# Causal mask of attention row scores: from a masked maximum on VectorE to a bf16 matmul into PSUM

### What is the reference?

```python
scores = jnp.einsum('bthd,bshd->bhts', q, k)
mask = jnp.tril(jnp.ones((T, T), dtype=scores.dtype))
scores = scores * mask                    # masked scores are 0, not minus infinity
attn = jax.nn.softmax(scores / T ** 0.5, axis=-1)
out = jnp.einsum('bhts,bshd->bthd', attn, v).reshape(B, T, H * Dh)
return out @ Wo
```

### What does the change do?

A tile `above` holds 0 on and below the diagonal and the lowest number above it, a tile `identb2` the identity in bf16. After each head's row scores of a unit that reaches the diagonal, TensorE adds `above` to the diagonal square by a matmul with `identb2` as weights, in the same accumulation. VectorE then takes one plain maximum per unit, over two heads at once where the unit holds two. The 0 of the masked scores comes in by a clamp in `row_maxima`, one more small instruction per half; the last row of the sequence is not clamped.

```diff
--- before.py
+++ after.py
@@ -801,7 +801,10 @@
             mx = sb("mx", [P, SHORT, GH], F32)
             mx2 = sb("mx2", [P, SHORT, GH, 2], F32)
             both = sb("both", [P, SHORT, GH], F32)
-            lower = sb("lower", [P, HALF], BF16)
+            above = sb("above", [P, P], BF16)
+            identb2 = sb("identb2", [P, P], BF16)
+            floor = sb("floor", [P, SHORT, GH], F32)
+            clamped = sb("clamped", [P, SHORT, GH], F32)
             nbias = sb("nbias", [P, SHORT, NPART, GH], F32R)
             cT = sb("cT", [NPART * GH, HALF], F32R)
             pick = sb("pick", [NPART * GH, P], F32)
@@ -925,25 +928,31 @@
             def _(pool):
                 pool.memset(e0[:], 1.0).then_inc(ones_set, 1)
                 pool.memset(ones[:], 1.0).then_inc(table_done, 1)
-                pool.memset(lower[:], 1.0).then_inc(table_self, 1)
+                pool.memset(above[:], 0.0).then_inc(table_self, 1)
+                pool.memset(floor[:], 0.0).then_inc(table_self, 1)
+                pool.tensor_copy(identb2[:], ident[:]).then_inc(table_done, 1)
                 pool.memset(behind[:], 1.0).then_inc(table_self, 1)
                 pool.memset(pick[:], 0.0).then_inc(table_self, 1)
                 pool.iota(total[0][:].bitcast(I32), pattern=[[-1, HALF]], base=T - 1, channel_multiplier=0).then_inc(table_self, 1)
                 pool.iota(total[1][:].bitcast(I32), pattern=[[-1, HALF]], base=HALF - 1, channel_multiplier=0).then_inc(table_self, 1)
                 pool.memset(vbehind[:, T:T + 1], 0.0).then_inc(table_self, 1)
-                pool.wait_ge(table_self, 6)
+                pool.wait_ge(table_self, 7)
                 for half in range(2):
                     pool.tensor_copy(count[:, half * HALF:(half + 1) * HALF], total[half][:].bitcast(I32)).then_inc(table_done, 1)
                 pool.affine_select(out=behind[:], in_=behind[:], compare_op=ALU.is_ge, fill=0.0, base=0,
                                    pattern=[[-1, P]], channel_multiplier=1).then_inc(table_done, 1)
-                pool.affine_select(out=lower[:, HALF - P:HALF], in_=lower[:, HALF - P:HALF], compare_op=ALU.is_ge, fill=0.0, base=0,
+                pool.affine_select(out=above[:], in_=above[:], compare_op=ALU.is_ge, fill=LOWEST, base=0,
                                    pattern=[[-1, P]], channel_multiplier=1).then_inc(table_done, 1)
+
+
+                pool.affine_select(out=floor[:, SHORT - 1, :], in_=floor[:, SHORT - 1, :], compare_op=ALU.not_equal, fill=LOWEST, base=1 - P,
+                                   pattern=[[0, GH]], channel_multiplier=1).then_inc(table_done, 1)
                 for z in range(NPART):
                     pool.affine_select(out=pick[:].rearrange("r (h d) -> r h d", h=GH), in_=pick[:].rearrange("r (h d) -> r h d", h=GH),
                                        compare_op=ALU.not_equal, fill=1.0, base=z * GH, pattern=[[1, GH], [0, DH]], channel_multiplier=-1).then_inc(table_self, 1)
-                    pool.wait_ge(table_self, 7 + z)
+                    pool.wait_ge(table_self, 8 + z)
                 pool.tensor_scalar(pick_r[:], pick[:], 1.0, None, ALU.mult).then_inc(table_done, 1)
-                pool.wait_ge(table_done, 6)
+                pool.wait_ge(table_done, 8)
 
                 def masked(n, blk):
                     pool.wait_ge(exp_done, NST * n + GH * (blk + 1))
@@ -992,14 +1001,18 @@
                               qstack[n % 2][0:ROWS, h, half * HALF + at:(half + 1) * HALF], start=True, stop=True).then_inc(st_done, 1)
 
                 def row_scores(m, u):
-                    i, heads, first, width, _, _ = UNITS[u]
+                    i, heads, first, width, valid, diagonal = UNITS[u]
                     if u in (0, EARLY):
                         for loaded in (q_loaded, k_loaded):
                             pe.wait_ge(loaded[m % 2][u // EARLY], (m // 2 + 1) * 3 * DMA)
                     wait(pe, unit_read, NU * m + u - 1)
                     for a, h in enumerate(heads):
                         ins = pe.matmul(ps_s[u % 2][:, a * width:(a + 1) * width], qstack[m % 2][0:STACK_K, h, i * P:(i + 1) * P],
-                                        kstack[m % 2][0:STACK_K, h, first:first + width], start=True, stop=True)
+                                        kstack[m % 2][0:STACK_K, h, first:first + width], start=True, stop=not diagonal)
+                        if diagonal:
+
+                            at = a * width + valid - P
+                            ins = pe.matmul(ps_s[u % 2][:, at:at + P], identb2[:], above[:], start=False, stop=True)
                     ins.then_inc(s_done, 1)
 
                 def products(at, sums):
@@ -1041,7 +1054,7 @@
                             ins = pe.matmul(ps_misc[:, t * P:(t + 1) * P], v_sb[(n + 1) % 2][:, half * SHORT + t, :], behind[:], start=True, stop=True)
                     ins.then_inc(misc_done, 1)
 
-                pe.wait_ge(table_done, 6)
+                pe.wait_ge(table_done, 8)
                 pe.wait_ge(ones_done, 2 * GH)
 
                 for n in range(-1, STEPS):
@@ -1092,7 +1105,7 @@
                             elif half == 0:
                                 act.wait_ge(misc_read, misc_no(n, ("behind", 1)) + 1)
                             elif n < 0:
-                                act.wait_ge(table_done, 6)
+                                act.wait_ge(table_done, 8)
                             ins = act.activation(vbehind[:, tile * P:(tile + 1) * P], ps_misc[:, t * P:(t + 1) * P], ACT.Identity,
                                                  bias=vbehind[:, (tile + 1) * P:(tile + 1) * P + 1])
                             if t:
@@ -1120,32 +1133,30 @@
                     for h in range(GH):
                         dve.tensor_copy(kstack[s][MAX_ROW:ROWS, h, :].rearrange("p (a t) -> p a t", a=2),
                                         e0[MAX_ROW:ROWS, :].unsqueeze(1).broadcast_to([NPART, 2, HALF])).then_inc(ones_done, 1)
-                dve.wait_ge(table_done, 6)
+                dve.wait_ge(table_done, 8)
 
                 def maximum(m, u):
                     i, heads, first, width, valid, diagonal = UNITS[u]
                     dve.wait_ge(s_done, NU * m + u + 1)
                     s = ps_s[u % 2][:].rearrange("p (a w) -> p a w", a=len(heads))
-                    for a, h in enumerate(heads):
-                        to = mx[:, i, h:h + 1] if i < SHORT else mx2[:, i - SHORT, h, first // HALF:first // HALF + 1]
-                        row = s[:, a, 0:valid]
-                        if diagonal:
-
-                            ins = dve.tensor_tensor_reduce(row, row, lower[:, HALF - valid:HALF], 1.0, 0.0 if i < QT - 1 else LOWEST,
-                                                           ALU.mult, ALU.max, accum_out=to)
-                        else:
-                            ins = dve.tensor_reduce(to, row, AX_X, ALU.max)
-                    ins.then_inc(unit_read, 1)
+                    at = slice(heads[0], heads[-1] + 1)
+                    to = mx[:, i, at] if i < SHORT else mx2[:, i - SHORT, at, first // HALF]
+                    dve.tensor_reduce(to, s[:, :, 0:valid], AX_X, ALU.max).then_inc(unit_read, 1)
 
                 def row_maxima(m, half):
 
-                    own = Count(nmax_self, 3 * m + half)
+                    own = Count(nmax_self, 5 * m + 2 * half)
                     dve.wait_ge(unit_read, NU * m + (NU if half else EARLY))
                     top = mx
                     if half:
                         own(dve.tensor_tensor(both[:], mx2[:, :, :, 0], mx2[:, :, :, 1], ALU.max))
                         dve.wait_ge(nmax_self, own.upto())
                         top = both
+                        own(dve.tensor_tensor(clamped[:], top[:], floor[:], ALU.max))
+                    else:
+                        own(dve.tensor_scalar(clamped[:], top[:], 0.0, None, ALU.max))
+                    dve.wait_ge(nmax_self, own.upto())
+                    top = clamped
                     if half or m:
                         dve.wait_ge(misc_done, misc_no(m - 1, ("max", 1 - half)) + 1)
                     own(dve.tensor_scalar(nbias[:, :, 0, :], top[:], -1.0, None, ALU.mult))
```

### What did one profiled run look like?

One profiled execution on the slowest core, in us unless ns is written; L12 is line 12 of the kernel. 1 busy time (PEld: TensorE's weight loads), 2 busy tenths in 40 slices (PEclk: granted clock), 3 DMA queues, 4 the chain that ended last, 5 costly groups with the idle time before them and its releaser, 6 DMA issues. The chain is left out here.

```text
span 2044.8 us, 30296 instructions
## 1 busy us (share of the span) xinstructions
PE 1835.7 (90%) x9562; PEld 1186.4 (58%) x9562; DVE 1224.4 (60%) x2616; ACT 910.4 (45%) x1774; POOL 797.1 (39%) x716
## 2 busy tenths in 40 slices
PE   7999998799999999999999779888888889798886
PEld 6787877444444444444444357666666667576765
DVE  6556674767777777776777164546364545455563
ACT  2232332155555555555555444434353434444454
POOL 3100000222333232233333246656565555565665
PEclk9899999599999999999999889998999989998998
DMA  7464555634444444444442230100102020202000
GB/s 272 169 224 162 216 197 208 133 89 109 98 112 104 98 98 98 100 108 92 91 91 60 76 87 11 44 25 7 63 1 67 1 70 1 68 1 63 5 22 21
DMA packets 133916, 182.07 MB, mean 89 GB/s; under 512 B 12386, under 2 KB 62562, under 8 KB 133230
## 3 DMA queue, kind: packets, MB, share of 16 engines
q1 hardware_dynamic: 133742, 179.96, 31.5%
HBM read 109.13 MB, written 70.27 MB: 88 GB/s over the span
## 5 line engine op out<-in xcount | busy, mean ns | idle before, releaser
L1111 ACT ACTIVATE probsT<-ps_st 128x512 f32<-128x512 f32 (+3 forms) x768 | 349.4, 488 | 332.8 <-PE ps_st L991 327.0
L1517 PE MATMUL bank<-h_part,guT 128*128 128x512 f32 x1408 | 400.5, 407 | 25.8 <-ACT acc L1605 11.1
L1729 DVE SCALAR_TENSOR_TENSOR acc<-bank,gsc,acc 128x512 f32<-128x512 f32 x352 | 263.7, 749 | 261.7 <-ACT acc L1605 183.0
L1001 PE MATMUL ps_s<-kstack,qstack 96*128 96x512 f32 (+1 forms) x768 | 310.1, 437 | 26.6 <-DMA kstack<-k_hi 13.3
L1517 PEld LDWEIGHTS bank<-h_part,guT 128*128 128x128 f32 x1408 | 268.6, 194 | 108.7 <-ACT acc L1605 18.4
L1526 PE MATMUL ps_y<-dnT,act_part 128*128 128x512 f32 x1056 | 311.2, 408 | 20.8 <-POOL act_part L1440 10.6
L1134 DVE CUSTOM_DVE_ANT_0 ps_s<-ps_s,lower 128x384 f32<-128x384 f32 (+3 forms) x512 | 245.1, 510 | 134.9 <-PE ps_s L1001 129.6
L1447 POOL TENSOR_TENSOR acc<-acc,second 128x512 f32<-128x512 f32 x176 | 231.3, 1320 | 209.2 <-DVE acc L1729 208.0
L1001 PEld LDWEIGHTS ps_s<-kstack,qstack 96*128 96x128 f32 x768 | 142.9, 197 | 279.7 <-DVE mx L1134 110.2
L991 PE MATMUL ps_st<-qstack,kstack 98*128 98x512 f32 (+2 forms) x768 | 261.7, 361 | 0.0
L951 POOL TENSOR_SCALAR_AFFINE_SELECT probsT<-probsT 128x512 f32<-128x512 f32 x128 | 81.2, 634 | 433.9 <-ACT probsT L1111 433.9
(11 more groups left out here) (133 smaller groups left out, 1987.6 us busy)
## 6 DMA issues: line engine op xcount, KB each, us to landing
qstack<-q_hi SPq DMA_DIRECT2D x64, 256.0 KB, 4.3
kstack<-k_hi SPq DMA_DIRECT2D x64, 256.0 KB, 5.9
xh<-in_L_attn_x_dram SPq DMA_DIRECT2D x32, 256.0 KB, 4.1
q_hi<-qk_out SPq DMA_DIRECT2D x32, 256.0 KB, 2.1
q_lo<-qk_out SPq DMA_DIRECT2D x32, 256.0 KB, 2.5
k_hi<-qk_out SPq DMA_DIRECT2D x32, 256.0 KB, 2.0
k_lo<-qk_out SPq DMA_DIRECT2D x32, 256.0 KB, 2.3
v_rows<-v_out SPq DMA_DIRECT2D x32, 256.0 KB, 2.0
```

The costliest lines, as they stand in the source:

```text
L1001: ins = pe.matmul(ps_s[u % 2][:, a * width:(a + 1) * width], qstack[m % 2][0:STACK_K, h, i * P:(i + 1) * P], kstack[m % 2][0:STACK_K, h, f ...
L1111: act.activation(probsT[blk % RING][:, h, at:HALF], ps_st[u % RING][:, at:HALF], ACT.Exp).then_inc(exp_done, 1)
L1517: ins = pe.matmul(span.bank(unit)[:], guT[:, g, o:o + P], h_part[y][:, g, :], start=(y == 0), stop=(y == 1))
L1729: dve.scalar_tensor_tensor(out=a, in0=span.bank(unit)[:], scalar=gsc[:, o:o + 1], in1=a, op0=ALU.mult, op1=ALU.add).then_inc(dve_freed, 1)
```

### What were the times without the change?

| what | value |
|---|---|
| profiled execution | 2046.56 us, span 2044.8 us, mean granted TensorE clock 0.955 |
| TensorE matmul / VectorE / ScalarE / GpSimd busy | 90% / 60% / 45% / 39% of the span |
| row-score matmul, all (L1001) | 310.1 us, x768, mean 437 ns |
| masked maximum, all shapes (L1134) | 245.1 us, x512, mean 510 ns |
| plain maximum 128x512 (L1137) | 170.2 us, x256, mean 685 ns |

### Did it help?

Change in run time: +2.6%.

The changed kernel takes 2096.36 us, median of four runs (2093.51 to 2105.37), against 2045.93 us for the kernel before with the runs of the same session: a ratio of 1.0255, 95% interval 1.023 to 1.0281, some 50 us slower. The profiled execution has a span of 2091.8 us, where the one of before had 2044.8 us.

The account below looks back on a forecast made before the run. The prediction took TensorE to bound the attention stage: masks add 53 to 75 us, about 15 us of stalls and 4 us of lead-in come off, so plus 30 to 55 us; it predicted 2080 us, range 2040 to 2115.

Parts of the forecast that it names:

- TensorE paces the attention steps: Attention stage: TensorE sets the pace; VectorE often waits for its 48 row-score matmuls a step, 100.1 us at the masked maxima.
- the 3 to 4 us estimated: Maxima in each attention step: VectorE saves 3 to 4 us, of which at most 1 us is on the path.
- a 128-column mask costs 0.11 to 0.16 us: Mask matmuls on TensorE: each square costs about 0.11 us for its weight load, up to 0.16 with the change of type.
- about 15 us of stalls would be absorbed or shortened: Attention stage: about 15 us of stalls are absorbed or shortened, set against the cost of the masks.
- the lead-in gives about 4 us back: Lead-in, with TensorE on row scores only and VectorE slower: the maxima's saving comes off in full, about 4 us once.
- The forecast of plus 30 to 55 us: Whole kernel: masks cost more than stalls and lead-in give back, so 30 to 55 us slower; chance of slower 0.74.
- the masks less the relief: Whole kernel: masks add 53 to 75 us in 15 steps, less about 15 us of stalls and 4 us of lead-in.
- The other side: Attention steps: if row-score weight-load stalls (157 us) are real, shorter maxima win, about 2010 us; chance of faster 0.12.

### Why was the prediction right, and where its sum was off?

The main cause: the change adds 32 small matmuls a step to TensorE, which sets the pace of the attention stage, and each lengthens the step by 0.107 us, while for VectorE, which it relieves, TensorE's matmuls hardly waited (6.9 us in 620). With the mask matmuls left out the kernel took 2040.48 us, with them added to the old maxima 2103.0 us, and with the whole change 2096.36 us, against 2046 us before.

- **That TensorE paces the attention steps** was right. VectorE lost 2.0 us of work per set of maxima, less than the 3 to 4 us estimated, and with the cheaper maxima alone a step stayed at 47.80 us against 47.85.
- **That a 128-column mask costs 0.11 to 0.16 us**, worked out from a weight load that keeps the next one away for 0.11 us, was right in size: 3.44 us a step over 32 masks is 0.107 us net, and by TensorE's busy time some 0.12 us before what came back. That columns are not the price was shown by masks of 16, 128 and 256 columns (51.16, 51.28 and 51.37 us a step). What sets the price instead is argued, not shown. It fits the weight load: between the starts of a row score's load and of the next lies 0.11 us in the trace of before (705.30 and 705.41 us), and the matmul behind the mask gets its columns through 0.07 us later than it did. But the load behind the mask was not shortened in any run, and the part of the change of type stays open: a mask of 256 columns in fp32r cost as much (51.15 us a step), but so wide a mask fills that time with its columns alone, and a narrow one in fp32r was not run. The Trainium skill, "TensorE: Matmul & The Clock Gate", section "LDWEIGHTS (loading the stationary operand)", puts a load at its columns divided by 1.2, in ns, so by estimate 107 ns for 128; the trace agrees with the 0.11 us from one load to the next, while the loads themselves are recorded with 0.19 us. Its section "Back-to-back issue gap" has the distance of load-and-matmul pairs set by both operations together; that columns alone do not set it, the masks of 16 and 128 columns at 0.103 and 0.107 us bear out, while the 131 ns that it states for 512 columns are not met: from a 512-column row score to the next matmul it was 0.23 us in the trace of before (706.00 and 706.23 us), and here the measurement decides.
- **That about 15 us of stalls would be absorbed or shortened** was the step that was furthest off: it was taken at twice what came back. Between two markers 14 steps apart TensorE's idle time fell from 21.5 to 14.5 us, so some 7 us came back, and TensorE's matmuls had waited for maxima for only 6.9 us in 620 us of the kernel before. Stalls of weight loads that end with VectorE's name are mostly no stalls of TensorE: the row scores' loads show 161.6 us of them also with the cheaper maxima and the masks left out, in a step as long as before.
- **That the lead-in gives about 4 us back, because VectorE is the slower there,** was wrong. From 365 to 400 us of the kernel before TensorE was busy for 30.8 us and VectorE for 25.3 us; TensorE's granted clock was 0.50, the lower of its two levels (1.2 GHz). With the cheaper maxima alone the row scores ahead of the first transposed score were 1.2 us shorter. That the time from the first row score to the marker in the first step fell from 65.5 to 60.4 us, close to the forecast, is luck: the other 3.9 us came with a clock that rose earlier. With the masks it rose to 67.0 us (first row score at 362.34 us, marker at 429.35), and the row scores ahead of the first transposed score took 37.6 us in place of 35.5: the lead-in has 32 masks as well, which the sum had left out.
- **The forecast of plus 30 to 55 us, 2080 us in the middle,** held 2096 us in its range because the price of a mask was about right. The terms are the masks less the relief, 53 to 75 less 19, which is 34 to 56. Measured, the masks of 15 steps come to some 59 us (15 times 32 at 0.123), of the 15 us some 7 came back, and in place of 4 us gained the lead-in lost 1.5. The 2080 itself, 36 us above the 2044 of the kernel before, lies below the middle of the stated 30 to 55, for which no reason was given; that, too, is part of the 16 us by which it was low.
- **The other side, two-buffer turnaround at VectorE as the pace with 2010 us,** did not come about: with the cheaper maxima alone the kernel took 6 us less, none of it in the steps.

### What carries over to other kernels?

Before work is moved from one engine to another, look at which of the two the other waits for: here VectorE idled behind TensorE, so 32 us of relief for it were worth nothing in the steps, and 512 small matmuls cost 50 us. Price a small matmul with weights of its own by the gap between two weight loads (0.11 us here) and not by its columns, which changed little from 16 to 256, and count the matmul behind it, which gets its columns through later. Before a saving from stalls goes into a sum, look how long the matmuls themselves stood idle. Idle time of a weight load with another engine's name on it counts only where the matmuls too stood idle.

### What did the runs show of the hardware that was not expected?

- A mask matmul of 16 columns holds TensorE up nearly as long as one of 256: 51.16 and 51.37 us a step, with 24 of the 32 masks at 256 columns, so 0.007 us for each of 32 between them. Between matmuls of fp32r a bf16 matmul of 128 columns and an fp32r one of 256 cost the same (51.28 and 51.15 us a step), though the weight load of the bf16 identity is recorded with 97 ns and those of row scores with 190. The bf16 load is recorded at the start of its own matmul (both at 714.59 us), the fp32r one 0.23 us ahead of it (714.17 and 714.40 us).
- The step from masked to plain maximum saves VectorE little at full width: 706 ns for the masked 512 columns, with a 141 ns accumulator read that overlaps the next instruction, and 686 ns for the plain one. Two heads at once save more: 692 ns for 2 x 256 columns in one instruction, where one head alone took 449.
